# Attention in a one-core language-model tower: value products issued for two steps at a time, and GpSimd adding up both heads' denominators in query block 1

## The chip, the cores and the metric

The kernel runs on one core of one Trainium2 chip. The metric is the device time of one execution in microseconds; the median of three runs is taken. TensorE multiplies matrices into PSUM, VectorE (DVE), ScalarE (ACT) and GpSimd (POOL) work elementwise, SyncE (SP) issues the DMAs. Each engine works through its own instructions in order and waits on semaphores for the others.

## What is computed

A token embedding of 2048 tokens with 256 features, an attention layer and a feed-forward layer, each behind a layer norm and added to the stream. The change lies in the attention alone, which has 16 heads of 64 features:

```python
q = _rmsnorm((x @ Wq).reshape(B, T, H, D), q_rms_w)
k = _rmsnorm((x @ Wk).reshape(B, T, H, D), k_rms_w)
v = (x @ Wv).reshape(B, T, H, D)
gate = softplus(einsum('bthd,hd->bht', k, u_n) / sqrt(D))
bias = where(causal, -dist * omega_eff * gate, -inf)
scores = einsum('bihd,bjhd->bhij', q, k) / sqrt(D) + bias
attn = softmax(scores, axis=-1)
y = einsum('bhij,bjhd->bihd', attn, v).reshape(B, T, H * D) @ Wproj
```

## The kernel before

The kernel has three stages: embedding, norm and projections; attention; output projection and feed-forward. Attention takes heads in eight pairs. For each pair the 2048 queries come in four blocks of 512 (blocks 0 to 3), and for block b the keys come in 4(b+1) tiles of 128. One tile of keys against one block of queries, for both heads, is a step: 4 + 8 + 12 + 16 = 40 steps per pair (`STEPS`), numbered k. The last four steps of a block lie on the diagonal, are masked and narrow from 512 to 128 columns. A body of the loop on each engine covers two pairs (80 steps).

TensorE, per step and per head (`steps` of the tensor block): two score products (L1058, L1061; on the diagonal a mask product L1060 between them) into one of three PSUM banks, then one row-maximum product `max_unit` (L1009) for a block that comes some 20 steps later, in one of two PSUM banks. `max_unit` waits until VectorE has read the product two before it (`mx_read`). Behind both heads stand the value products of step k-2 (`pv`, L1026): for each head a 128x64 product of fp32 values with the fp32 probabilities, which run as two passes each; the two heads fill the two halves of the array's columns. In the steps of `misc_at` one more thing follows: either a row transpose (`transpose_rows`, L1012, steps 5, 21 and 33), which turns the negated maxima of 8 or 16 query rows into rows for the score product, or the sum products (L1038, steps 3, 7, 15 and 27), which add up a block's denominators over partitions with 64 columns of ones for each head.

ScalarE takes exp of each head's scores into a ring of ten fp32 buffers `PB` (L808), that is five steps. Behind sum products it takes logarithm and reciprocal (L788, L791) first.

The denominators are added up elementwise in `acc` by `add_up` (L409 for the first tile of a block, L412 for the others): head 0 on VectorE, head 1 on GpSimd.

VectorE, per step (`steps` of the vector block): two maximum reads (L1371, on the diagonal L1368), in steps 4, 20 and 32 the negation `negate` (L1377, L1380) that the row transpose one step later waits for, then the add of step k-1, then, in the step after sum products, the output product (L1391).

These lines of TensorE's step set the order of the work:

```python
1068                            e.wait_ge(mx_read, iv * (2 * NMAX) + (at - 1))
1069                            max_unit(m, mpar)
1070                    if not (isinstance(iv, int) and iv == 0 and k < 2):
1071                        pv(iv, k - 2)
1072                    for i, kind, upar, what in misc_at(iv, k):
1073                        misc(i, kind, iv, upar, what)
```

Of the kernel before, what the change touches and what calls it, by code (L numbers as in the profile page):

```python
# [20 lines left out]
P = 128  # L21
NT = T // P
NP = H // 2
BLK = 512
# [11 lines left out]
NC = 5  # L36
MAX_ROW = P - 1
S_RING, MX_RING, P_RING = 3, 2, 10
WST = 4


# [22 lines left out]
def tower(nc, x, tok_table, op_table, var_table, const_table, struct_table, special_table,  # L64
# [5 lines left out]
    with ctx:  # L70
# [3 lines left out]
        def sem(name):  # L74
            return ctx.enter_context(nc.semaphore(name))
# [91 lines left out]
        bts = sb("bts", [P, 2, 2, NSTEP], F32, att)  # L167
        mxp = sb("mxp", [P, 2, NB, 2 * TPB, NB], F32, att)
        nmf = sb("nmf", [P, 2, TPB, 2], F32, att)
        nm = sb("nm", [P, 2, 2, TPB], F16, att)  # L170
        carry = sb("carry", [P, NMAX], F32, att)
        mrow = sb("mrow", [2 * 2 * TPB, P], F16, att)
        ones = sb("ones", [P, D], F32, att)
# [87 lines left out]
        ld_v = [sem(f"ld_v_{c}") for c in range(NB)]  # L261
        s_done, exp_done, pv_done = sem("s_done"), sem("exp_done"), sem("pv_done")
        sums = [sem("sums_a"), sem("sums_b")]
        mx_done, mx_read = sem("mx_done"), sem("mx_read")
        nm_ready, mrow_in = sem("nm_ready"), sem("mrow_in")
        misc_done, misc_read = sem("misc_done"), sem("misc_read")
# [125 lines left out]

        block = ctx.enter_context(nc.Block())

        def add_up(e, eng, iv, k, hd):

            par, s_ = divmod(k, NSTEP)
            b, j = STEPS[s_]
            c0 = P * max(j - TPB * b, 0)
            done = iv * PER_BODY + k  # L400
            src = PB[:, (2 * k + hd) % P_RING, c0:]
            dst = acc[:, b % 2, hd, c0:]
            e.wait_ge(exp_done, done * 2 + hd + 1)
            if j == 0:

                if not (isinstance(iv, int) and iv == 0 and par == 0 and b < 2):
                    e.wait_ge(misc_done, sums_done(iv, par, b - 2) if b >= 2 else sums_done(iv, par - 1, b + 2))

                eng.tensor_tensor(dst, src, ones[:, 0:1].broadcast_to([P, BLK]), ALU.mult).then_inc(sums[hd], 1)  # L409
            else:  # L410
                e.wait_ge(sums[hd], done)
                eng.tensor_tensor(dst, dst, src, ALU.add).then_inc(sums[hd], 1)  # L412

        NCONST = 3 + 2 + H + NB

# [136 lines left out]
        def _(e):  # L552
# [94 lines left out]
            e.wait_ge(o_done, 2)  # L647
            def steps(iv, first, end):
                for k in range(first, end):
                    add_up(e, g, iv, k, 1)  # L650

            bodies(e, steps)
# [40 lines left out]
        def _(e):  # L693
# [99 lines left out]
            def steps(iv, first, end):  # L793
                for k in range(first, end):
                    par, s_ = divmod(k, NSTEP)
                    b, j = STEPS[s_]
                    c0 = P * max(j - TPB * b, 0)
                    q = iv * 2 + par
                    if s_ == 0:

                        a.activation(bts[:, par, :, :], BT[:, bass.ds(q * 2, 2), :], ACT.Copy).then_inc(ac, 1)
                        e.wait_ge(ac, q + 1)
                    for hd in range(2):
                        unit = 2 * k + hd
                        e.wait_ge(s_done, iv * (2 * PER_BODY) + unit + 1)
                        at_least(e, pv_done, iv * PER_BODY + ((unit - P_RING) // 2 + 1))
                        at_least(e, sums[hd], iv * PER_BODY + ((unit - P_RING) // 2 + 1))
                        a.activation(PB[:, unit % P_RING, c0:], s_bank(unit)[:, c0:], ACT.Exp,  # L808
                                     bias=bts[:, par, hd, s_:s_ + 1], scale=0.125).then_inc(exp_done, 1)
                    for i, kind, upar, what in misc_at(iv, k):  # L810
                        misc(i, kind, iv, upar, what)
# [104 lines left out]
        def _(e):  # L916
# [91 lines left out]
                q0 = BLK * b + P * qt  # L1008
                pe.matmul(dst, BM[:, hd, q0:q0 + P], A1[:, r, hd, BLK * c:BLK * c + n], start=True, stop=True).then_inc(mx_done, 1)  # L1009

            def transpose_rows(n):
                return pe.transpose(bank(MISC)[0:n, 0:P // 2].bitcast(F16), nm[:, 0:n // (2 * TPB), :, :].rearrange("p b h t -> p (b h t)"), ident16[:, :])  # L1012

            def pv(iv, k):
                par, s_ = divmod(k, NSTEP)
# [14 lines left out]
            def misc(i, kind, iv, upar, what):  # L1030
                e.wait_ge(misc_read, iv * NMISC + (i + 1))
                if kind == "row":
                    e.wait_ge(nm_ready, iv * 6 + (3 * upar + {(2,): 2, (3,): 3, (0, 1): 4}[what]))
                    transpose_rows(2 * TPB * len(what)).then_inc(misc_done, 1)
                else:
                    for hd in range(2):
                        e.wait_ge(sums[hd], iv * PER_BODY + (NSTEP * upar + BLOCK_END[what]))
                        last = pe.matmul(bank(MISC)[D * hd:D * (hd + 1), :], ones[:, :], acc[:, what % 2, hd, :], start=True, stop=True)  # L1038
                    last.then_inc(misc_done, 1)

            def steps(iv, first, end):
                for k in range(first, end):
# [10 lines left out]
                    for hd in range(2):  # L1053
# [8 lines left out]
                        if hd < len(units):  # L1062
# [4 lines left out]
                                e.wait_ge(ld_bm[MAXES[m][0]], iv * 32 + 16 * (at // NMAX) + 16)  # L1067
                            e.wait_ge(mx_read, iv * (2 * NMAX) + (at - 1))
                            max_unit(m, mpar)
                    if not (isinstance(iv, int) and iv == 0 and k < 2):  # L1070
                        pv(iv, k - 2)
                    for i, kind, upar, what in misc_at(iv, k):
                        misc(i, kind, iv, upar, what)

            e.wait_ge(consts, NCONST)
            e.wait_ge(ct_copied, 2)
# [4 lines left out]
                at_least(e, mx_read, m - 1)  # L1081
                max_unit(m, 0)
            e.wait_ge(nm_ready, 1)
            transpose_rows(2 * 2 * TPB).then_inc(misc_done, 2)
            bodies(e, steps)
            pv(LAST, PER_BODY - 2)
            pv(LAST, PER_BODY - 1)
# [109 lines left out]
        def _(e):  # L1197
# [157 lines left out]
            e.wait_ge(k_stored, 16 * (NT // 2))  # L1355
            e.wait_ge(v_stored[1], 16 * (NT // 2))
            e.wait_ge(c_stored, 16)
            v.memset(ones[:, :], 1.0).then_inc(o_done, 2)

            def max_read(m, r, count):  # L1360
# [32 lines left out]
            def steps(iv, first, end):  # L1393
                for k in range(first, end):
                    par, s_ = divmod(k, NSTEP)
                    units = list(max_units(iv, k))
                    for at, mpar, m in units:
                        max_read(m, mpar, iv * (2 * NMAX) + (at + 1))
                    last_pair = isinstance(iv, int) and iv == LAST and par == 1
                    if s_ in T_AT and not (last_pair and T_AT[s_] == (0, 1)):  # L1400
                        blocks = T_AT[s_]
                        reads = NMAX * par + LEAD + 2 * s_ + 2
                        if last_pair:
                            reads = min(reads, 2 * NMAX)
                        r = 1 - par if blocks == (0, 1) else par
                        rows = [i for i, use in enumerate(MISC_USES) if use[1] == "row" and use[0] <= k]
                        e.wait_ge(misc_done, iv * NMISC + (rows[-1] + 2 if rows else 1))
                        negate(r, blocks, iv * (2 * NMAX) + reads, iv * 8 + (dv0 + 2 + 4 * par + {4: 1, 20: 2, 32: 4}[s_]))
                    if not (isinstance(iv, int) and iv == 0 and k == 0):
                        add_up(e, v, iv, k - 1, 0)  # L1410
                    if k > 0:
                        for i, kind, upar, what in misc_at(iv, k - 1):
                            if kind == "sums":
                                output(iv, upar, what)

            bodies(e, steps)
            add_up(e, v, LAST, PER_BODY - 1, 0)
            output(LAST, 1, NB - 1)

            fd = Chain(ff_dve)  # L1420
# [123 lines left out]
```

## Time and profile before

| | us |
|---|---|
| median of three runs | 1173.09 (1172.34 to 1174.35) |
| span of the profiled execution | 1172.2 |
| TensorE busy in it | 1062.2 |
| VectorE busy | 941.9 |
| ScalarE busy | 662.1 |
| GpSimd busy | 599.2 |

The page gives for each engine the time in which it had an instruction at work. The chain that ended last follows, from the last instruction back, what each one waited for. In the timeline a line is one instruction or a run of equal ones, with its start, its duration and, in brackets, how long the engine was idle before it and who ended that. Matmuls are pipelined, so a matmul's duration is longer than the distance to the next one's start: the pace is read from starts. The value products appear as x4: two heads, two passes each.

### The profile page before, as it was taken

The numbers are of one execution on the slowest core, as the hardware profiler recorded it, in microseconds if no ns is written. First come the engines' busy times: TensorE is split into PE (matmuls) and PEld (weight loads), VectorE is DVE, ScalarE is ACT, GpSimd is POOL, SyncE is SP. The second block draws the span as 40 slices with busy tenths as digits, with TensorE's granted clock in tenths as the row PEclk, the third lists the DMA queues.
The fourth block names the chain that finished last, engine by engine and source line by source line (L and its number), as shares of the span: only waits on it lengthen the run. The fifth ranks groups of instructions, "written<-read, shape, count | busy, mean of one in ns | idle before, by whom it ended". The sixth has DMA issues, their size and how long they took to land.

```text
span 1172.2 us, 21634 instructions
## 1 busy us (share of the span) xinstructions
PE 1062.2 (91%) x5528; PEld 506.9 (43%) x5528; DVE 941.9 (80%) x2052; ACT 662.1 (56%) x1122; POOL 599.2 (51%) x480
## 2 busy tenths in 40 slices
PE   2599999825999999899999899999999999898997
PEld 1477777611333333233333333333333333397664
DVE  4789898756878988687988777988998997386798
ACT  3366666610555665456556456566566566555884
POOL 3789996500465455355455345545545545410354
PEclk9889999955999999999999999999999999999997
DMA  4134345363201301401401400220230110000002
GB/s 142 63 118 139 116 148 168 132 165 81 61 20 54 91 22 39 98 15 47 106 15 37 112 20 24 79 63 19 72 76 19 56 31 1 21 2 1 1 1 72
DMA packets 91590, 74.56 MB, mean 64 GB/s; under 512 B 9266, under 2 KB 86840, under 8 KB 91480
## 3 DMA queue, kind: packets, MB, share of 16 engines
q1 hardware_dynamic: 89944, 71.16, 21.3%
q0 software_dynamic: 1536, 2.11, 0.7%
q8 instruction: 47, 0.77, 0.3%
q14 instruction: 63, 0.52, 0.2%
HBM read 46.64 MB, written 27.61 MB: 63 GB/s over the span
## 4 chain that ended last, share of the span: by engine, by line
PE 75%; DVE 6%; issue 6%; DMA 4%; POOL 3%; ACT 3%; SPq 1%; DVEq 1%; ACTq 0%; POOLq 0%
PE PS L1026 24%; PE PS L1058 13%; PE PS L1009 10%; PE PS L1061 10%; PE PS L1105 4%; PE PS L931 4%; PE PS L1133 3%; PE PS L1038 2%; DMA qT_d<-STQ 2%; DMA E<-L_tok_special_table_dram,spec_ids 1%; PE PS L1144 1%; PE PS L1060 1%; DVE mxp L1371 1%; PE PS L939 1%; POOL KW L632 1%
## 5 line engine op out<-in xcount | busy, mean ns | idle before, releaser
L808 ACT ACTIVATE PB<-PS,bts 128x512 f32<-128x512 f32 (+3 forms) x640 | 383.1, 621 | 255.3 <-PE PS L1061 220.1
L412 POOL TENSOR_TENSOR acc<-acc,PB 128x512 f32<-128x512 f32 (+3 forms) x288 | 343.9, 1194 | 270.1 <-ACT PB L808 269.5
L1371 DVE TENSOR_REDUCE mxp<-PS 128x1 f32<-128x512 f32 x384 | 257.9, 686 | 93.8 <-PE PS L1009 92.5
L1026 PE MATMUL PS<-PB,V 128*64 128x512 f32 (+3 forms) x1280 | 304.5, 555 | 0.0
L1009 PE MATMUL PS<-A,BM 128*128 128x512 f16 (+3 forms) x640 | 229.4, 362 | 21.5 <-DMA BM<-qT_d 11.1
L1058 PE MATMUL PS<-B,A 128*128 128x512 f16 (+3 forms) x640 | 227.6, 356 | 12.8 <-issue 8.1
L412 DVE TENSOR_TENSOR acc<-acc,PB 128x512 f32<-128x512 f32 (+3 forms) x288 | 220.2, 765 | 16.7 <-ACT PB L808 15.6
L1061 PE MATMUL PS<-B,A 128*128 128x512 f16 (+3 forms) x640 | 224.4, 351 | 0.0
L1058 PEld LDWEIGHTS PS<-B,A 128*128 128x128 f16 x640 | 62.3, 97 | 248.0 <-ACT PB L808 165.0
L1368 DVE CUSTOM_DVE_ANT_0 PS<-PS,mask_m 128x128 f32<-128x128 f32 (+3 forms) x256 | 125.3, 495 | 21.3 <-issue 20.8
L1026 PEld LDWEIGHTS PS<-PB,V 128*64 128x64 f32 x1280 | 63.7, 135 | 108.5 <-issue 93.8
L1009 PEld LDWEIGHTS PS<-A,BM 128*128 128x128 f16 x640 | 63.2, 99 | 85.4 <-DVE mxp L1371 21.1
L409 POOL TENSOR_TENSOR acc<-PB,ones 128x512 f32<-128x512 f32 x32 | 33.6, 1050 | 128.6 <-ACT PB L808 128.6
L931 PE MATMUL PS<-wh,XH 128*128 128x512 f32 x192 | 82.5, 430 | 4.6 <-DVE QN L1306 3.4
L1061 PEld LDWEIGHTS PS<-B,A 128*128 128x128 f16 x640 | 63.2, 99 | 34.7 <-issue 1.4
L931 PE MATMUL PS<-wl,XH 128*128 128x512 f32 x192 | 77.8, 405 | 0.0
L931 PE MATMUL PS<-wh,XL 128*128 128x512 f32 x192 | 77.7, 405 | 0.0
L1060 PE MATMUL PS<-mask_s,identb 128*128 128x128 bf16 x256 | 56.6, 222 | 0.0
L632 POOL TENSOR_TENSOR KW<-KN,wqk 128x1024 f32<-128x1024 f32 x16 | 41.6, 2602 | 22.5 <-DVE KN L1306 22.0
L672 POOL TENSOR_TENSOR TL<-TT,TH 128x512 fp32r<-128x512 f32 x13 | 20.8, 1602 | 62.6 <-ACT TH L853 62.6
L931 PEld LDWEIGHTS PS<-wh,XH 128*128 128x128 f32 x192 | 37.7, 196 | 13.2 <-issue 4.7
L931 PEld LDWEIGHTS PS<-wh,XL 128*128 128x128 f32 x192 | 37.3, 194 | 9.2
(199 smaller groups left out, 1421.0 us busy)
## 6 DMA issues: line engine op xcount, KB each, us to landing
v_d<-VS SPq DMA_DIRECT2D x16, 512.0 KB, 2.6
qT_d<-STQ SPq DMA_DIRECT2D x8, 1024.0 KB, 6.0
kT_d<-STK SPq DMA_DIRECT2D x8, 1024.0 KB, 6.3
B<-qT_d SPq DMA_DIRECT2D x32, 256.0 KB, 3.6
A<-kT_d SPq DMA_DIRECT2D x32, 256.0 KB, 2.8
V<-v_d SPq DMA_DIRECT2D x32, 256.0 KB, 3.2
A<-kT_d SPq DMA_DIRECT2D x8, 512.0 KB
BM<-qT_d SPq DMA_DIRECT2D x32, 128.0 KB, 5.3
```

The lines of the kernel that those rows point to most:

```text
L412: eng.tensor_tensor(dst, dst, src, ALU.add).then_inc(sums[hd], 1)
L632: g.tensor_tensor(KW[:, :, :], KN[:, :, :], wqk[:, :].rearrange("p (o d) -> p o d", o=1).broadcast_to([P, H, D]), ALU.mult).then_inc(kw_re ...
L808: a.activation(PB[:, unit % P_RING, c0:], s_bank(unit)[:, c0:], ACT.Exp, bias=bts[:, par, hd, s_:s_ + 1], scale=0.125).then_inc(exp_done, 1)
L931: last = pe.matmul(dst[:, ck, :], xs[:, r, half, :], ws[:, half, m, 512 * ck:512 * (ck + 1)], start=k == 0, stop=k == 5)
L1009: pe.matmul(dst, BM[:, hd, q0:q0 + P], A1[:, r, hd, BLK * c:BLK * c + n], start=True, stop=True).then_inc(mx_done, 1)
L1026: last = pe.matmul(o_bank(b)[rows, c0:], V[:, j, rows], PB[:, (2 * k + hd) % P_RING, c0:], start=j == 0, stop=j == block_tiles(b) - 1)
L1058: pe.matmul(dst, A1[:, par, hd, keys], B1[:, hd, queries], start=True, stop=False)
L1060: pe.matmul(dst[:, 0:P], identb[:, :], mask_s[:, :], start=False, stop=False)
L1061: pe.matmul(dst, A2[:, hd, keys], B2[:, hd, queries], start=False, stop=True).then_inc(s_done, 1)
L1105: last = pe.matmul(bank(t % 2)[:, 0:C], xs[:, t % 2, pair, :], ws[:, pair, :], start=k == 0 and pair == 0, stop=k == 2 and pair == NP - 1)
L1368: v.tensor_tensor_reduce(out=src, in0=src, in1=mask_m[:, BLK - n:], scale=1.0, scalar=3 * NEG, op0=ALU.add, op1=ALU.max, accum_out=to).the ...
L1371: v.tensor_reduce(to, src, AX.X, ALU.max).then_inc(mx_read, 1)
```

## The change

Value products are issued in odd steps only, for the two steps k-3 and k-2 together, and thus one step later than before for every even step. Row transposes come ahead of them in their step, sum products behind them as before. The row transpose now always has 128 rows of maxima, the unused ones set to zero once, so that it has the full 128-column form. VectorE's adds for head 0 are made in odd steps only, for steps k-1 and k, so that the odd step's add comes ahead of the next step's maximum reads. In query block 1 (steps 4 to 11) GpSimd makes the adds of both heads, and a third semaphore counts them; `added` tells which semaphore and which count stand for a step's add.

```diff
+PV_GROUP = 2
+POOL_BLOCKS = (1,)
...
-        nm = sb("nm", [P, 2, 2, TPB], F16, att)
+        nm = sb("nm", [P, P // (2 * TPB), 2, TPB], F16, att)
...
+        def on_pool(s_, hd):
+            return hd == 1 or STEPS[s_][0] in POOL_BLOCKS
+
+        def added(iv, k, hd):
+
+            par, s_ = divmod(k, NSTEP)
+            same = [x for x in range(NSTEP) if on_pool(x, hd) == on_pool(s_, hd)]
+            s = sums[1] if hd == 1 else sums_pool_a if on_pool(s_, hd) else sums[0]
+            return s, iv * (2 * len(same)) + (len(same) * par + same.index(s_) + 1)
...
             else:
-                e.wait_ge(sums[hd], done)
-                eng.tensor_tensor(dst, dst, src, ALU.add).then_inc(sums[hd], 1)
+                e.wait_ge(*added(iv, k - 1, hd))
+                eng.tensor_tensor(dst, dst, src, ALU.add).then_inc(added(iv, k, hd)[0], 1)
...
                 for k in range(first, end):
+                    if STEPS[k % NSTEP][0] in POOL_BLOCKS:
+                        add_up(e, g, iv, k, 0)
                     add_up(e, g, iv, k, 1)
...
-                        at_least(e, sums[hd], iv * PER_BODY + ((unit - P_RING) // 2 + 1))
+                        at_least(e, *added(iv, k - P_RING // 2, hd))
...
-            def transpose_rows(n):
-                return pe.transpose(bank(MISC)[0:n, 0:P // 2].bitcast(F16), nm[:, 0:n // (2 * TPB), :, :].rearrange("p b h t -> p (b h t)"), ident16[:, :])
+            def transpose_rows():
+                return pe.transpose(bank(MISC)[:, 0:P // 2].bitcast(F16), nm[:, :, :, :].rearrange("p b h t -> p (b h t)"), ident16[:, :])
...
-                    if not (isinstance(iv, int) and iv == 0 and k < 2):
-                        pv(iv, k - 2)
-                    for i, kind, upar, what in misc_at(iv, k):
-                        misc(i, kind, iv, upar, what)
+                    uses = misc_at(iv, k)
+                    for i, kind, upar, what in uses:
+                        if kind == "row":
+                            misc(i, kind, iv, upar, what)
+                    if k % PV_GROUP == PV_GROUP - 1:
+                        for before in range(PV_GROUP + 1, 1, -1):
+                            if not (isinstance(iv, int) and iv == 0 and k < before):
+                                pv(iv, k - before)
+                    for i, kind, upar, what in uses:
+                        if kind == "sums":
+                            misc(i, kind, iv, upar, what)
...
+            e.wait_ge(bt_ready, NB)
+            ch.wait(e)
+            v.memset(nm[:, 2:, :, :], 0.0)
             v.memset(ones[:, :], 1.0).then_inc(o_done, 2)
...
-                    if not (isinstance(iv, int) and iv == 0 and k == 0):
-                        add_up(e, v, iv, k - 1, 0)
+                    if k % PV_GROUP == PV_GROUP - 1:
+                        for at in range(k - PV_GROUP + 1, k + 1):
+                            if STEPS[at % NSTEP][0] not in POOL_BLOCKS:
+                                add_up(e, v, iv, at, 0)
```

## Rows read from the trace of the kernel before

**Rows 1.** The page: busy time of engines, chain that ended last by engine and line

```profile
PE 1062.2 (91%) x5528; PEld 506.9 (43%) x5528; DVE 941.9 (80%) x2052; ACT 662.1 (56%) x1122; POOL 599.2 (51%) x480
...
PE 75%; DVE 6%; issue 6%; DMA 4%; POOL 3%; ACT 3%; SPq 1%; DVEq 1%; ACTq 0%; POOLq 0%
PE PS L1026 24%; PE PS L1058 13%; PE PS L1009 10%; PE PS L1061 10%; PE PS L1105 4%; PE PS L931 4%; PE PS L1133 3%; PE PS L1038 2%; DMA qT_d<-STQ 2%; DMA E<-L_tok_special_table_dram,spec_ids 1%; PE PS L1144 1%; PE PS L1060 1%; DVE mxp L1371 1%; PE PS L939 1%; POOL KW L632 1%
```

**Rows 2.** Stretches: busy us (instructions) of each engine in one pair, granted clock

```profile
core 0: us, PE busy (x) PEld busy (x) DVE busy (x) ACT busy (x) POOL busy (x), PEclk, DMA share, GB/s
387.00:477.00 90.00, 90.00 (x456) 30.84 (x455) 77.96 (x198) 53.48 (x92) 47.80 (x42) 1.00 0.21 56
```

**Rows 3.** Chain in order of time, steps 15 and 16: start, us, what

```profile
415.18 1.01 PE PS L1026 x4
416.19 0.86 PE PS L1038 x4
417.05 0.32 PE PS L1058
417.37 0.22 PE PS L1061
```

**Rows 4.** Timeline of step 18: start, us, engine, line, operation, out<-in

```profile
421.80 0.39 PE L1058 MATMUL PS<-B,A 128*128 128x512 f16 x1
...
422.24 0.38 PE L1009 MATMUL PS<-A,BM 128*128 128x512 f16 x1
...
422.60 1.33 ACT L808 ACTIVATE PB<-PS,bts 128x512 f32<-128x512 f32 x2 [1.07 <-PE PS L1061]
422.66 1.34 DVE L1371 TENSOR_REDUCE mxp<-PS 128x1 f32<-128x512 f32 x2 [0.46 <-PE PS L1009]
...
422.89 0.38 PE L1009 MATMUL PS<-A,BM 128*128 128x512 f16 x1
...
423.91 0.68 DVE L412 TENSOR_TENSOR acc<-acc,PB 128x512 f32<-128x512 f32 x1
424.11 1.61 POOL L412 TENSOR_TENSOR acc<-acc,PB 128x512 f32<-128x512 f32 x1 [0.78 <-ACT PB L808]
...
424.21 0.39 PE L1058 MATMUL PS<-B,A 128*128 128x512 f16 x1
```

**Rows 5.** Timeline of steps 5 to 7: a product behind its read, an add behind GpSimd's

```profile
393.40 0.68 DVE L1371 TENSOR_REDUCE mxp<-PS 128x1 f32<-128x512 f32 x1
...
394.14 0.10 PEld L1009 LDWEIGHTS PS<-A,BM 128*128 128x128 f16 x1 [0.45 <-DVE mxp L1371]
...
398.47 1.27 POOL L412 TENSOR_TENSOR acc<-acc,PB 128x512 f32<-128x512 f32 x1 [1.19 <-ACT PB L808]
...
398.57 1.72 DVE L412 TENSOR_TENSOR acc<-acc,PB 128x512 f32<-128x512 f32 x1
```

**Rows 6.** Groups by shape: full-width adds, count, busy us, mean ns, idle before

```profile
L412 POOL TENSOR_TENSOR acc<-acc,PB 128x512 f32<-128x512 f32 x192 | 265.1, 1381 | 203.0 <-ACT PB L808 202.8
...
L412 DVE TENSOR_TENSOR acc<-acc,PB 128x512 f32<-128x512 f32 x192 | 171.3, 892 | 12.0 <-ACT PB L808 11.6
```

**Rows 7.** Timeline: first score products of steps 24, 25 and 26

```profile
434.72 0.39 PE L1058 MATMUL PS<-B,A 128*128 128x512 f16 x1
...
436.55 0.39 PE L1058 MATMUL PS<-B,A 128*128 128x512 f16 x1
...
438.16 0.39 PE L1058 MATMUL PS<-B,A 128*128 128x512 f16 x1
```

**Rows 8.** Timeline of steps 32 and 33: first score, negation, GpSimd's add, row transpose

```profile
453.16 0.39 PE L1058 MATMUL PS<-B,A 128*128 128x512 f16 x1
...
455.39 0.24 DVE L1377 TENSOR_REDUCE nmf<-mxp 128x8 f32<-128x8 f32 x2
455.46 1.26 POOL L412 TENSOR_TENSOR acc<-acc,PB 128x512 f32<-128x512 f32 x1 [0.78 <-ACT PB L808]
...
455.67 1.16 DVE L1380 TENSOR_SCALAR nm<-nmf 128x8 f16<-128x8 f32 x2
...
457.82 0.22 PE L1012 MATMUL PS<-ident,nm 128*16 128x128 f16 x1
```

**Rows 9.** Timeline of step 16, behind sum products: first score, exponentials

```profile
416.98 0.39 PE L1058 MATMUL PS<-B,A 128*128 128x512 f16 x1
...
418.34 1.25 ACT L808 ACTIVATE PB<-PS,bts 128x512 f32<-128x512 f32 x2
```

More of the change, by code:

```diff
@@ L263, in tower @@
         sums = [sem("sums_a"), sem("sums_b")]
+        sums_pool_a = sem("sums_pool_a")
         mx_done, mx_read = sem("mx_done"), sem("mx_read")
@@ L407, in add_up @@
                     e.wait_ge(misc_done, sums_done(iv, par, b - 2) if b >= 2 else sums_done(iv, par - 1, b + 2))
-                eng.tensor_tensor(dst, src, ones[:, 0:1].broadcast_to([P, BLK]), ALU.mult).then_inc(sums[hd], 1)
+                eng.tensor_tensor(dst, src, ones[:, 0:1].broadcast_to([P, BLK]), ALU.mult).then_inc(added(iv, k, hd)[0], 1)
             else:
-                e.wait_ge(sums[hd], done)
-                eng.tensor_tensor(dst, dst, src, ALU.add).then_inc(sums[hd], 1)
+                e.wait_ge(*added(iv, k - 1, hd))
+                eng.tensor_tensor(dst, dst, src, ALU.add).then_inc(added(iv, k, hd)[0], 1)
         NCONST = 3 + 2 + H + NB
@@ L1033, in misc @@
                     e.wait_ge(nm_ready, iv * 6 + (3 * upar + {(2,): 2, (3,): 3, (0, 1): 4}[what]))
-                    transpose_rows(2 * TPB * len(what)).then_inc(misc_done, 1)
+                    transpose_rows().then_inc(misc_done, 1)
                 else:
                     for hd in range(2):
-                        e.wait_ge(sums[hd], iv * PER_BODY + (NSTEP * upar + BLOCK_END[what]))
+                        e.wait_ge(*added(iv, NSTEP * upar + BLOCK_END[what] - 1, hd))
                         last = pe.matmul(bank(MISC)[D * hd:D * (hd + 1), :], ones[:, :], acc[:, what % 2, hd, :], start=True, stop=True)
@@ L1083, in _ @@
             e.wait_ge(nm_ready, 1)
-            transpose_rows(2 * 2 * TPB).then_inc(misc_done, 2)
+            transpose_rows().then_inc(misc_done, 2)
             bodies(e, steps)
@@ L1416, in _ @@
             bodies(e, steps)
-            add_up(e, v, LAST, PER_BODY - 1, 0)
             output(LAST, 1, NB - 1)
```

## The prediction, made before the changed kernel ran

> **What bounds the kernel now.** I read the page's busy shares and its chain first. TensorE works 91% of the span and carries 75% of the chain that ended last; value products (L1026), score products (L1058, L1061) and row-maximum products (L1009) lead it [rows 1]. Then the table by stretches: in one head pair of the attention stage (90 us) TensorE shows 90.00 us busy at a granted clock of 1.00 and VectorE 78 us [rows 2]. So attention, eight pairs from about 291 to 1016 us, goes at TensorE's pace, and VectorE has some 12 us of room per pair. Everything the change touches lies there. The chain in order of time then shows what a step costs, the timeline where VectorE and GpSimd stand in it.
>
> I call the first score product of an even step 0. In a full-width step today a product of 512 columns takes 0.217 us (M2 at 422.89 against M1 at 422.24, three products on), and a step lasts 2.41 us (424.21 - 421.80) [rows 4]. Two of its six 512-column products are row maxima, called M1 and M2 here, and M3 and M4 in the odd step; R1 to R4 are VectorE's reads of them, A1 and A2 its two adds for head 0.
>
> **What grouping saves.** The value products of one step take 1.01 us when scores follow and precede, and the next score takes 0.32 instead of 0.22 [rows 3]. Where the sum products, which use the same 64-column form, come right behind, they cost only 0.86 for the same four passes [rows 3]. So a value pair right behind another costs 0.86 and saves 1.01 - 0.86 = 0.15, and one 0.32 becomes 0.22: 0.25 us for each merge. There are 20 merges per pair, 5.0 us. The three row transposes now have the full 128-column form and stand ahead of the value products, which spares each a change of form of its own, taken at 0.1: together 5.3 us per pair, 42 in all, if TensorE is never kept waiting. A two-step cycle of full width is then 2 x 2.41 - 0.25 = 4.57 us.
>
> **What it moves on VectorE.** Today one add stands behind the two reads of each step. Afterwards both adds of two steps stand behind the odd step's reads, and so ahead of R1 of the next cycle. There are only two maximum banks: M3 waits until R1 is done. Today value products lie between each pair of steps. Afterwards nothing lies between the even step and the odd one: M3 is due at 1.74 us (six products behind M1 at 0.44) and R1 ends at 0.86 + 0.68 = 1.54 (422.66 - 421.80; a read alone takes 0.68 [rows 5]) [rows 4]. With the 0.06 that such a product takes to start behind its read (394.14 against 393.40 + 0.68) [rows 5], the slack is 0.13 us. That product of 394.14 did stand still for its read [rows 5].
>
> **Who blocks the adds.** GpSimd's add and VectorE's add exclude each other: the GpSimd add from 398.47 to 399.74 made VectorE's add of 398.57 take 1.72 us instead of 0.68, ending 0.55 behind it [rows 5]; the other way round, VectorE's add of 423.91 made GpSimd's take 1.61 [rows 4]. Means of 0.89 and 1.38 us contain such waits [rows 6]. The Trainium skill, page SBUF — State Buffer, section "Who interferes with whom", has the rule that speaks against this change: an instruction of VectorE with two SBUF inputs and one of GpSimd that reads SBUF exclude each other, and the second blocks fully. Were the port shared in halves instead, each meeting would cost A2 about 0.6 rather than 1.1, and the sum below would be some 25 us lower; rows 5 side with the rule.
>
> Now a full-width cycle, by rows 4. Reads start 0.61 apart at best. R1 0.86, R2 1.51, R3 2.16, R4 2.81 (each 0.42 behind its product), A1 3.42. The exponentials of the second head end at 2.13 (422.60 + 1.33 - 421.80) and, the odd step starting 1.30 later, at 3.43; GpSimd starts 0.17 behind them (424.11): its even add runs 2.30 to 3.57, its odd one can start at 3.60. A1 therefore waits until 3.57 or just fits, and holds the lock to about 3.96 to 4.0. A2 needs A1's result (4.1 at the earliest), and by then GpSimd has waited since 3.60: it gets the lock, to 5.23. A2 ends at 5.78 to 5.94, the next R1 starts at 5.70 to 5.86, and its M3 can start at 6.45 to 6.61. So this circuit (reads, A1, GpSimd's add, A2) takes 4.7 to 4.9 us, against 4.57 for TensorE. What TensorE waits is the circuit less its own cycle:
> - full-width cycles without extras: 0.15 to 0.3; I take 0.3 per pair for all of steps 30 to 35, as the transposes below give VectorE time there.
> - cycles 0-1, 12-13 and 24-25, whose value products belong to the narrow end of the block before: TensorE's cycle is short. Steps 24 and 25 take 1.83 and 1.61 [rows 7], less 0.25 is 3.2; with the same working the others are 3.4 and 3.5. The wide adds now fall into these. Waits 1.4, 1.2 and 1.5: 4.1 per pair.
> - cycles 16-17 and 28-29: the even step also has the output product of the block before, one more 0.61 on VectorE: 0.6 each, 1.2 per pair.
> - the diagonal ends 20-23 and 36-39, narrow on TensorE, not on VectorE's reads: by the same walk 1.0 and 0.7, 1.7 per pair.
> - cycles 2-3, 14-15 and 26-27 end with sum products (0.86 us), time in which VectorE catches up; block 1 (steps 4 to 11) has no VectorE adds. Both 0.
>
> That is 7.3 us per pair. Each is bounded by 0 below (A2 ahead of GpSimd's add; a wait can't gain) and by about 20% more above, if A1 too meets much of an add. I take the walk, as rows 4 and 5 have its every duration.
>
> **Waits that are moved.** The row transpose at step 33 now stands 1.0 us earlier, ahead of the value products. It is due at 2.6 us after step 32 starts. VectorE's two scalings behind the maxima end at 456.83, which is 3.67 after 453.16, as they wait for GpSimd's add [rows 8]: TensorE waits 1.1 us (between 0 and 1.3). At step 5 the same scaling would come at 2.45; GpSimd's add for head 0, new there, starts at 1.36 + 0.67 + 0.17 = 2.2 by the exponential's delay behind sum products [rows 9] and holds until 3.24: 0.6 (0 to 0.8). At step 21 the maxima are narrow: 0.1. Together 1.8 per pair. Behind sum products ScalarE takes logarithm and reciprocal first, so the first exponential ends at 2.03 [rows 9]; the odd step's second score needs its bank at 1.95 and today has 1.0 us of value products ahead of it. 0.14 x 4 = 0.6 per pair.
>
> **Costed at nothing.** GpSimd takes head 0 of block 1: per pair 8 adds more, in that block 16 adds, ten of at most 1.27 us [rows 5] and six narrower, some 17 us against 17 us of steps (five at 2.41, three narrower); five steps of probability buffers (11 us) cover the lag, and without that cover it would cost about 1 us per pair. VectorE loses 6 us per pair off the path. Value products of even steps come one step later; the loads that wait for them count odd steps, except the next pair's keys, wanted some 40 us later, so the DMA queue of SyncE sees nothing. The one memset of the transposes' input is 0.1 us, once, ahead of the loop.
>
> **Sum.** Per pair 7.3 + 1.8 + 0.6 = 9.7 lost, 5.3 won: 4.4 slower, times seven is 31. In the last pair no next head is prepared, so VectorE has no reads after step 19 and step 33 has no transpose: about 4.3 lost there against 5.3, 1 won. 1172.2 of span + 30 = 1202; the median of the runs is 0.9 above the span, so **1203 us**.
>
> **The rivals.**
> - *Faster: TensorE keeps its cycle.* If A2 gets the lock ahead of GpSimd's odd add, or reads run far enough ahead, the 7.3 vanish; the moved waits stay: 5.3 - 2.4 = 2.9 per pair, 23 us: 1150. With those gone too, 1131. For it: 90.00 of 90 us are TensorE's, and VectorE's sum has 12 us of room. Against it: A2 must wait for A1, and GpSimd is waiting by then. It decides from 0.83 us: A1 and A2 have 5.55 - 3.42 = 2.13 us, 1.3 for themselves and the rest for the lock. By the Trainium skill, TensorEngine Tiling, "Key Properties", each change of tiling form drains the engine, which alone would give the 42 us; rows 3 show that drain, and a timeline without idle TensorE would bear it out. Chance 0.26.
> - *No change:* the waits come to 5.3 per pair, about half of what I walked. 1173, within 0.2% (about what a measurement of this kernel can tell from no change). Chance 0.08.
> - *The merge saves nothing* (the second value pair pays its own start), losses as walked: 1203 + 40 = 1243. Against it stand the sum products at 0.86. Chance 0.04.
> - My forecast, 1188 to 1219 (waits 20% either way): 0.62.
>
> Faster 0.26, same 0.08, slower 0.66. The range for 8 in 10 must reach into the faster case: 1148 to 1219.
>
> **What would show it.** In the profile after: four value products' passes in one piece of 1.87 us (right for the merge). GpSimd's add between two VectorE adds, the second about 1.6 long. TensorE idle before L1009's new line, released by VectorE's reads, over 40 us in all, largest in steps 2, 14 and 26; idle before the transposes, 8 to 14 us. Busy TensorE in a pair falls by 5 us either way. If that idle time stays under 15 us, my lock circuit is wrong and the time is near 1150.

## The result, and the profile after

The changed kernel takes 1211.5 us (median of four runs, 1211.1 to 1212.5) against 1172.7 of the kernel before on the same chip: 1.033 times as long, 95% interval 1.032 to 1.035. That is 38.8 us more, where 30 were forecast. Its profiled execution has a span of 1209.7 us.

The page of the profile after, busy time and the chain by engine, answers to [rows 1]:

```profile
PE 1048.0 (87%) x5528; PEld 532.2 (44%) x5528; DVE 961.3 (79%) x1989; ACT 647.7 (54%) x1122; POOL 658.5 (54%) x544
...
PE 51%; DVE 19%; issue 15%; DMA 4%; ACT 4%; POOL 3%; DVEq 2%; SPq 1%; ACTq 0%; POOLq 0%
```

TensorE has 14 us less to do and yet the end comes later. VectorE's share of the chain has gone from 6 to 19%, and that of "issue" (time in which an engine waited for nothing that the profile shows) from 6 to 15%. The stretch of one head pair, the second as in [rows 2]:

```profile
core 0: us, PE busy (x) PEld busy (x) DVE busy (x) ACT busy (x) POOL busy (x), PEclk, DMA share, GB/s
388.50:482.60 94.10, 87.48 (x453) 34.13 (x451) 80.68 (x188) 51.56 (x92) 54.54 (x48) 1.00 0.20 52
```

The pair has grown from 90 to 94 us, TensorE is idle in 6.6 of them, and the clock is full. The waits of TensorE by what released them (us in total, times, longest):

```profile
PE PS L1024 <- DVE mxp L1396: 35.4, 54, 3.4
PE PS L1024 <- DVE mxp L1393: 18.2, 20, 2.2
PE PS L1027 <- DVE nm L1405: 12.0, 15, 1.4
```

In the kernel before, the first two of these were 6.6 and 3.2 us and the third 1.4. So maximum products now wait 54 us for VectorE's reads, and the row transposes 12 us for its scaling. The groups by shape say what happened to the adds, beside 1381 and 892 ns of [rows 6]:

```profile
L425 POOL TENSOR_TENSOR acc<-acc,PB 128x512 f32<-128x512 f32 x224 | 303.0, 1362 | 185.8 <-ACT PB L823 181.1
L425 DVE TENSOR_TENSOR acc<-acc,PB 128x512 f32<-128x512 f32 x160 | 187.9, 1174 | 11.9 <-ACT PB L823 8.2
```

VectorE's add has become a third longer in the mean, as the timeline at steps 13 to 15 shows:

```profile
419.24 0.69 DVE L422 TENSOR_TENSOR acc<-PB,ones 128x512 f32<-128x512 f32 x1
...
419.59 1.46 POOL L425 TENSOR_TENSOR acc<-acc,PB 128x512 f32<-128x512 f32 x1 [0.26 <-ACT PB L823]
...
419.96 1.64 DVE L425 TENSOR_TENSOR acc<-acc,PB 128x512 f32<-128x512 f32 x1
...
421.52 1.87 DVE L1396 TENSOR_REDUCE mxp<-PS 128x1 f32<-128x512 f32 x3
...
422.25 0.10 PEld L1024 LDWEIGHTS PS<-A,BM 128*128 128x128 f16 x1 [1.42 <-DVE mxp L1396]
422.25 0.39 PE L1024 MATMUL PS<-A,BM 128*128 128x512 f16 x1 [0.92 <-DVE mxp L1396]
```

A1 runs unhindered. GpSimd's add waits for it, and A2 waits for GpSimd's: 1.64 us, to 421.60. R1 comes behind it, at 421.52, and M3 stands still until R1 has read its bank: its weights (PEld) for 1.42 us, the product for 0.92. The merge itself, in the chain in order of time:

```profile
404.86 1.87 PE PS L1041 x8
406.73 0.86 PE PS L1053 x4
407.58 0.32 PE PS L1073
```

Two steps' value products are one piece of 1.87 us, which is 1.01 + 0.86 of [rows 3].

### The profile page after: what moved, and what is told of

Same layout as the page of the kernel before. It is cut to its first block, busy times and chain, and to the rows that moved or that the text cites. A ratio compares the mean times of both kernels' runs of the same rounds, so it can differ in the third digit from the quotient of the medians.

```text
span 1209.7 us, 21634 instructions
## 1 busy us (share of the span) xinstructions
PE 1048.0 (87%) x5528; PEld 532.2 (44%) x5528; DVE 961.3 (79%) x1989; ACT 647.7 (54%) x1122; POOL 658.5 (54%) x544
## 4 chain that ended last, share of the span: by engine, by line
PE 51%; DVE 19%; issue 15%; DMA 4%; ACT 4%; POOL 3%; DVEq 2%; SPq 1%; ACTq 0%; POOLq 0%
PE PS L1041 14%; PE PS L1024 8%; PE PS L1073 7%; DVE mxp L1396 6%; PE PS L1076 5%; DVE acc L425 4%; PE PS L946 4%; PE PS L1127 4%; PE PS L1155 3%; PE PS L1053 2%; DMA qT_d<-STQ 2%; DVE acc L422 1%; DMA E<-L_tok_special_table_dram,spec_ids 1%; PE PS L1166 1%; DVE mxp L1393 1%
## 5 line engine op out<-in xcount | busy, mean ns | idle before, releaser
L823 ACT ACTIVATE PB<-PS,bts 128x512 f32<-128x512 f32 (+3 forms) x640 | 369.8, 622 | 280.3 <-PE PS L1076 249.3
L425 POOL TENSOR_TENSOR acc<-acc,PB 128x512 f32<-128x512 f32 (+3 forms) x344 | 394.8, 1160 | 229.6 <-ACT PB L823 222.5
L1396 DVE TENSOR_REDUCE mxp<-PS 128x1 f32<-128x512 f32 x384 | 254.3, 686 | 121.8 <-PE PS L1024 112.4
L1041 PE MATMUL PS<-PB,V 128*64 128x512 f32 (+3 forms) x1280 | 272.5, 547 | 0.2
L425 DVE TENSOR_TENSOR acc<-acc,PB 128x512 f32<-128x512 f32 (+3 forms) x232 | 234.3, 1010 | 17.0 <-ACT PB L823 11.3
L1041 PEld LDWEIGHTS PS<-PB,V 128*64 128x64 f32 x1280 | 78.7, 137 | 119.6 <-issue 75.4
L422 POOL TENSOR_TENSOR acc<-PB,ones 128x512 f32<-128x512 f32 x40 | 41.2, 1039 | 149.7 <-ACT PB L823 149.7
L803 ACT ACTIVATE lnr<-PS 128x512 f32<-128x512 f32 x32 | 19.1, 598 | 71.0 <-PE PS L1053 71.0
```

Source lines behind the costliest of these rows:

```text
L425: eng.tensor_tensor(dst, dst, src, ALU.add).then_inc(added(iv, k, hd)[0], 1)
L1041: last = pe.matmul(o_bank(b)[rows, c0:], V[:, j, rows], PB[:, (2 * k + hd) % P_RING, c0:], start=j == 0, stop=j == block_tiles(b) - 1)
L1396: v.tensor_reduce(to, src, AX.X, ALU.max).then_inc(mx_read, 1)
```

## Experiments

All were timed in three groups of runs, each on one chip and each beside the kernel before (1172.1 to 1173.2). Every ratio below is to the kernel before in the same group, with its 95% interval. The table has the length of each cycle in the second pair, in us, from the first score product of one even step to that of the next in the timeline. A column has the number of its experiment; "merged" is the cycle of before less 0.25. e4 has no column; its one cycle that differs much is named in its text.

```
steps  before merged after   e1    e2    e3    e5    e6    e8    e9   e11   e12
 0- 1   3.71   3.46   3.45  3.45  3.45  3.71  3.45  3.45  3.45  3.45  3.45  3.45
 2- 3   4.62   4.37   5.99  5.46  5.06  5.56  5.99  5.31  4.91  4.62  4.62  4.62
 4- 5   3.74   3.49   4.28  4.28  4.28  3.74  3.54  4.27  3.54  3.54  3.55  3.55
 6- 7   5.69   5.44   5.26  5.26  5.26  6.10  5.80  5.26  6.00  6.00  5.79  6.41
 8- 9   4.72   4.47   4.55  4.55  4.55  4.72  4.55  4.55  4.55  4.55  4.55  4.55
10-11   3.66   3.41   3.92  3.92  3.92  3.79  3.92  3.92  3.92  3.66  3.66  3.66
12-13   3.70   3.45   3.44  3.44  3.44  3.70  3.44  3.44  3.44  3.44  3.44  3.44
14-15   5.62   5.37   6.47  5.52  5.37  6.04  6.47  5.52  5.37  5.37  5.52  5.37
16-17   4.82   4.57   4.71  4.71  4.71  4.82  4.71  4.71  4.71  4.71  4.71  4.71
18-19   4.82   4.57   5.08  4.56  4.74  4.82  5.08  4.56  4.74  4.74  4.56  4.75
20-21   4.45   4.20   4.26  4.17  4.25  4.45  4.19  4.17  4.18  4.18  4.13  4.17
22-23   3.66   3.41   4.22  3.83  3.82  4.12  4.29  3.82  3.82  3.65  3.65  3.80
24-25   3.44   3.19   3.22  3.22  3.22  3.43  3.22  3.22  3.22  3.22  3.22  3.22
26-27   5.47   5.22   6.60  5.65  5.21  5.90  6.60  5.64  5.21  5.21  5.64  5.21
28-29   4.71   4.46   4.65  4.65  4.65  4.72  4.65  4.65  4.65  4.65  4.65  4.65
30-31   4.82   4.57   5.15  4.56  4.81  4.82  5.15  4.56  4.82  4.81  4.56  4.82
32-33   4.81   4.56   5.76  4.84  5.75  4.82  4.73  5.75  4.51  4.51  4.51  4.64
34-35   4.66   4.41   4.44  4.44  4.45  4.76  4.97  4.44  4.93  4.93  4.79  4.80
36-37   4.62   4.37   4.51  4.36  4.36  4.62  4.36  4.36  4.36  4.36  4.36  4.36
38-39   3.82   3.57   4.13  4.02  4.02  3.90  4.27  4.02  4.02  3.71  3.71  3.71
pair   89.57  84.57  94.09 88.90 89.33 92.54 93.38 89.65 88.35 87.32 87.08 87.89
```

### e1: GpSimd's adds one column wide

```diff
-                eng.tensor_tensor(dst, src, ones[:, 0:1].broadcast_to([P, BLK]), ALU.mult).then_inc(added(iv, k, hd)[0], 1)
+                eng.tensor_tensor(dst, src, ones[:, 0:1].broadcast_to([P, BLK]), ALU.add if eng is nc.gpsimd else ALU.mult).then_inc(added(iv, k, hd)[0], 1)
...
+                if eng is nc.gpsimd:
+                    dst, src = acc[:, b % 2, hd, c0:c0 + 1], PB[:, (2 * k + hd) % P_RING, c0:c0 + 1]
                 eng.tensor_tensor(dst, dst, src, ALU.add).then_inc(added(iv, k, hd)[0], 1)
```

(A block's first operation keeps its width, but on GpSimd it adds the ones instead of multiplying by them.) The kernel leaves out most of the denominators of head 1, and in block 1 of both heads.

> The changed kernel, but each GpSimd add takes one column instead of the tile's width, so most of GpSimd's part of the denominators is left out; the first add of each block keeps its width. Theory (VectorE's two adds meet a whole GpSimd add in between, and the next maximum read, and TensorE behind it, waits): the lock waits of 7.3 us and the blocked negations of 1.7 us per pair go; 0.6 us of late exponentials and 0.5 us of narrow reads in steps 10 and 11 stay. 1211.5 - 9.0 x 7.5 = about 1144 us, below the kernel before. Rival (the late, grouped value products themselves keep TensorE waiting): no relief from GpSimd, 1190 us or more.

It takes 1168.6 us, 0.996 times the kernel before (0.995 to 0.997). The groups by shape:

```profile
L427 DVE TENSOR_TENSOR acc<-acc,PB 128x512 f32<-128x512 f32 x160 | 110.6, 691 | 15.4 <-ACT PB L825 11.9
L427 POOL TENSOR_TENSOR acc<-acc,PB 128x1 f32<-128x1 f32 x344 | 92.0, 268 | 471.8 <-ACT PB L825 469.7
```

VectorE's add is back at 0.69 us. The pair falls by 5.2 us and the whole by 43. So meeting GpSimd's adds does cost more than the change's whole loss, but 25 us less is won back than expected: 4.3 us per pair above the merged cycle have another cause. They stand in cycles 2, 10, 22 and 38 (2.5 us), whose score products are narrow, in 26 (0.4), and in 4 and 32 (1.1), which have row transposes.

### e2: VectorE adds in each step again

```diff
-                    if k % PV_GROUP == PV_GROUP - 1:
-                        for at in range(k - PV_GROUP + 1, k + 1):
-                            if STEPS[at % NSTEP][0] not in POOL_BLOCKS:
-                                add_up(e, v, iv, at, 0)
+                    if not (isinstance(iv, int) and iv == 0 and k == 0) and STEPS[(k - 1) % NSTEP][0] not in POOL_BLOCKS:
+                        add_up(e, v, iv, k - 1, 0)
...
+            add_up(e, v, LAST, PER_BODY - 1, 0)
```

> The changed kernel, but VectorE makes one add per step again, that of the step before, as in the kernel before; value products stay grouped, block 1 stays on GpSimd. Theory: the even step's add starts at 2.1 us, ahead of GpSimd's at 2.3, the odd one at 3.9, so the next cycle's first read is on time in full-width cycles; of 7.3 us per pair some 2 stay, in the short cycles. 1211.5 - 5.3 x 7.5 = about 1172 us. Rival (grouping the value products is the cost, whatever the adds do): 1200 us or more.

1170.8 us, 0.9986 (0.9975 to 0.9997): the time is as expected, the places are not. With the adds spread, the merge's gain and its remaining waits cancel: cycles 14 and 26 are at the merged time, but the full-width ones (18, 30), whose reads were to be on time, at 4.74 and 4.81, near that of before. In cycle 30 the odd step's add still meets one of GpSimd:

```profile
446.72 1.70 DVE L425 TENSOR_TENSOR acc<-acc,PB 128x512 f32<-128x512 f32 x1
...
448.34 0.68 DVE L1396 TENSOR_REDUCE mxp<-PS 128x1 f32<-128x512 f32 x1
...
449.07 0.09 PEld L1024 LDWEIGHTS PS<-A,BM 128*128 128x128 f16 x1 [0.54 <-DVE mxp L1396]
```

The add takes 1.70 us instead of 0.69, and the read and the product behind it come late.

### e3: the order of VectorE's adds alone, on the kernel before

```diff
-                    if not (isinstance(iv, int) and iv == 0 and k == 0):
-                        add_up(e, v, iv, k - 1, 0)
+                    if k % 2 == 1:
+                        for at in (k - 1, k):
+                            add_up(e, v, iv, at, 0)
...
-            add_up(e, v, LAST, PER_BODY - 1, 0)
```

> The kernel before, with VectorE's adds of two steps made together in the odd step; value products stay in every step, head 1 alone on GpSimd. Theory: the circuit takes 4.7 to 4.9 us against a TensorE cycle of 4.82, and 1.0 us of value products between the even and the odd step gives the reads slack, so only the short cycles at the start of blocks lose, 0.2 to 0.5 us each: 1177 us (1173 to 1183). Rival (the order of the adds alone makes the loss): 1200 us or more.

1195.0 us, 1.019 (1.017 to 1.021): a miss, as 22 us instead of 5 go. Two adds ahead of R1 cost even where value products lie between all steps. Five cycles (2, 6, 14, 22, 26) carry 2.7 of the 3.0 us per pair. TensorE's waits:

```profile
PE PS L1009 <- DVE mxp L1371: 14.2, 38, 1.4
...
PE PS L1009 <- DVE mxp L1368: 10.6, 20, 1.3
```

They sum to 24.8 us against 9.8 in the kernel before.

### e4: block 1 on GpSimd alone, on the kernel before

```diff
+POOL_BLOCKS = (1,)
...
+                    if STEPS[k % NSTEP][0] in POOL_BLOCKS:
+                        add_up(e, g, iv, k, 0)
                     add_up(e, g, iv, k, 1)
...
-                    if not (isinstance(iv, int) and iv == 0 and k == 0):
+                    if not (isinstance(iv, int) and iv == 0 and k == 0) and STEPS[(k - 1) % NSTEP][0] not in POOL_BLOCKS:
                         add_up(e, v, iv, k - 1, 0)
```

Adds and value products stay in each step.

> The kernel before, with the denominators of block 1 of both heads added up by GpSimd and nothing else changed. Theory: it hides, since five steps of buffers cover GpSimd's lag and VectorE has room: 1172 us (1169 to 1175). Rival (GpSimd, with 16 adds in 17 us, falls behind and holds the exponentials): 1 us or more per pair, 1180 us or more.

1173.7 us, 1.0015 (1.0002 to 1.0028), as expected. The move costs 0.2 to 3.3 us by that interval. The profile has it in cycle 6, which takes 6.06 us in the second pair instead of 5.69.

### e5: the row transposes behind the value products again

```diff
-                    for i, kind, upar, what in uses:
-                        if kind == "row":
-                            misc(i, kind, iv, upar, what)
                     if k % PV_GROUP == PV_GROUP - 1:
                         ...
                     for i, kind, upar, what in uses:
-                        if kind == "sums":
-                            misc(i, kind, iv, upar, what)
+                        misc(i, kind, iv, upar, what)
```

> The changed kernel, but row transposes stand behind the value products again, as in the kernel before. Theory (in steps 5 and 33 TensorE waits 0.65 and 1.2 us for the negated maxima, which are ready 1 us later than the transpose is due): 1211.5 - 0.65 x 8 - 1.2 x 7 = 1198 us. Rival (VectorE is late anyhow, and the time saved at the transpose is lost at the next maximum product): 1208 us or more.

1204.8 us, 1.027 (1.025 to 1.029): 6.7 us won, half of what was expected. Cycles 4 and 32 fall by 0.74 and 1.03, but 6 and 34 grow by 0.54 and 0.53, which leaves 0.70 for the pair, an estimated 5 us in all. In the profiles the first and the last pair also win 1.3 and 1.5 us in cycle 2, which has no transpose; the last section comes back to that. The timeline of the changed kernel at step 5 and of e5 at the same place:

```profile
400.42 0.82 DVE L1405 TENSOR_SCALAR nm<-nmf 128x8 f16<-128x8 f32 x1
...
401.29 0.23 PE L1027 MATMUL PS<-ident,nm 128*128 128x128 f16 x1 [0.58 <-DVE nm L1405]
...
402.70 0.38 PE L1024 MATMUL PS<-A,BM 128*128 128x512 f16 x1
```

```profile
398.24 0.82 DVE L1401 TENSOR_SCALAR nm<-nmf 128x8 f16<-128x8 f32 x1
...
399.27 0.23 PE L1027 MATMUL PS<-ident,nm 128*128 128x128 f16 x1
...
399.57 0.67 DVE L1392 TENSOR_REDUCE mxp<-PS 128x1 f32<-128x512 f32 x1
...
400.30 0.39 PE L1024 MATMUL PS<-A,BM 128*128 128x512 f16 x1 [0.37 <-DVE mxp L1392]
```

The same slow scaling holds up both. Where the transpose doesn't wait for it, the next maximum product waits for the read that is queued behind it on VectorE.

### e6: GpSimd's odd add waits for VectorE's second

```diff
                     if STEPS[k % NSTEP][0] in POOL_BLOCKS:
                         add_up(e, g, iv, k, 0)
+                    elif k % PV_GROUP == PV_GROUP - 1:
+                        e.wait_ge(*added(iv, k, 0))
                     add_up(e, g, iv, k, 1)
```

> The changed kernel, but in odd steps outside block 1 GpSimd's add also waits for VectorE's add of the same step, so that it can't come between VectorE's two adds. Theory (GpSimd's add between the two adds is most of what separates 1211.5 from the 1168.6 with GpSimd's adds of one column): 1183 us, the rest being the transposes' waits and A1 behind the even add. Rival (the length and place of VectorE's own adds, or any GpSimd add in the neighbourhood): 1200 us or more.

1176.8 us, 1.003 (1.0015 to 1.0043), 6 us below what was expected: one wait on GpSimd takes back 35 of the 39 us, with no work left out. The timeline of the cycle that was shown above for the changed kernel:

```profile
412.67 0.69 DVE L422 TENSOR_TENSOR acc<-PB,ones 128x512 f32<-128x512 f32 x1
...
413.39 0.69 DVE L425 TENSOR_TENSOR acc<-acc,PB 128x512 f32<-128x512 f32 x1
...
414.00 1.88 DVE L1398 TENSOR_REDUCE mxp<-PS 128x1 f32<-128x512 f32 x3
...
414.36 2.62 POOL L425 TENSOR_TENSOR acc<-acc,PB 128x512 f32<-128x512 f32 x2 [1.59 <-ACT PB L825]
...
414.74 0.10 PEld L1026 LDWEIGHTS PS<-A,BM 128*128 128x128 f16 x1 [0.47 <-DVE mxp L1398]
```

A2 now follows A1 at once, GpSimd's two adds run while VectorE reads, and the weights of M3 wait 0.47 us for R1 instead of 1.42. The full-width cycles 18 and 30 come to 4.56 us, the 4.57 worked out for TensorE alone.

### e8: adds in each step and transposes behind

```diff
                     for i, kind, upar, what in uses:
-                        if kind == "sums":
-                            misc(i, kind, iv, upar, what)
+                        misc(i, kind, iv, upar, what)
...
-                    if k % PV_GROUP == PV_GROUP - 1:
...
+                        add_up(e, v, iv, k - 1, 0)
```

These are the edits of e2 and e5 together.

> The changed kernel with one VectorE add per step again, as in the run that gave 1170.8, and with row transposes behind the value products again. Theory: its cycles at steps 4 and 32, 0.54 and 0.94 us above the kernel before, lose the transposes' waits: 1170.8 - 0.65 x 8 - 1.2 x 7 = 1157 us. Rival (those waits give VectorE time that it needs): 1166 us or more.

1163.5 us, 0.9925 (0.991 to 0.994): half the expected further gain, by the same giving back in cycles 6 and 34.

### e9: narrow cycles not grouped

e8, and in four cycles the value products go out step by step:

```diff
+                    apart = s_ - s_ % 2 in (2, 10, 22, 38)
+                    for before in ((2,) if apart else (3, 2) if k % 2 == 1 else ()):
+                        if not (isinstance(iv, int) and iv == 0 and k < before):
+                            pv(iv, k - before)
...
-                    if k % PV_GROUP == PV_GROUP - 1:
...
```

> As the run beside it with one add per step and transposes behind, but in the cycles at steps 2, 10, 22 and 38, the narrow ends of the blocks, the value products of the two steps stand apart again, one pair in each step. Theory (in narrow steps the two maximum banks bind: the odd step's product waits for a read that has no value products ahead of it): these cycles, 0.44, 0.26, 0.16 and 0.20 us above the kernel before, return to its times, 1.06 x 7.5 = 8 us less: 1149 us. Rival (those cycles are bound by VectorE's work whatever TensorE's order): 1157 us.

1154.6 us, 0.984 (0.981 to 0.986), 6 us above what was expected, as e8, from which it starts, had come out 6.5 above its own expectation. Cycles 2, 10 and 22 are back at the times of before, 38 is 0.1 below. Cycle 10 is the plainest, as block 1 has no adds on VectorE. The changed kernel and e9 there:

```profile
412.35 0.38 PE L1024 MATMUL PS<-A,BM 128*128 128x512 f16 x1
...
412.77 1.89 DVE L1396 TENSOR_REDUCE mxp<-PS 128x1 f32<-128x512 f32 x3 [1.34 <-PE PS L1024]
412.84 0.38 PE L1024 MATMUL PS<-A,BM 128*128 128x512 f16 x1
...
413.52 0.39 PE L1024 MATMUL PS<-A,BM 128*128 128x512 f16 x1
```

```profile
402.15 0.38 PE L1024 MATMUL PS<-A,BM 128*128 128x512 f16 x1
402.46 1.08 PE L1041 MATMUL PS<-PB,V 128*64 128x512 f32 x4
...
403.65 0.38 PE L1024 MATMUL PS<-A,BM 128*128 128x512 f16 x1
```

R1 starts on time, 0.42 behind its product, and VectorE had stood idle for 1.34 us before it; M3 is ready before the read's 0.70 us are over and starts 0.05 behind it, at 413.52. In e9 the value products fill that gap.

### e11: GpSimd's wait, transposes behind, narrow cycles not grouped

```diff
+                    elif k % PV_GROUP == PV_GROUP - 1:
+                        e.wait_ge(*added(iv, k, 0))
...
+                    apart = s_ - s_ % 2 in (2, 10, 22, 38)
+                    for before in ((2,) if apart else (3, 2) if k % 2 == 1 else ()):
...
```

The wait of e6 and the order of e9 on TensorE, with VectorE's adds as in the change.

> The changed kernel with three edits together: GpSimd's odd-step add waits for VectorE's as in the run that gave 1176.8, row transposes stand behind the value products, and value products stand apart in the cycles at steps 2, 10, 22 and 38. Theory (the three costs lie in different cycles and nearly add up): 1176.8 less 1.3 us per pair for the narrow cycles and 0.6 net for the transposes, about 1162 us; against one add per step (1154.6) it wins 0.2 us each at steps 18 and 30 and loses 0.4 at step 26. Rival (the costs stand in for each other): 1170 us or more.

1151.2 us, 0.9805 (0.979 to 0.982), 11 us better than expected. The two cures add up: cycles 18 and 30 are at 4.56 and cycles 2, 10, 22 and 38 at e9's times. Cycles 4, 6, 32 and 34 win 1.1 us per pair over e6 where 0.6 was put down; that makes up some 4 of the 11 us, and the rest was not traced. It is the fastest of all, 22 us below the kernel before and 60 below the change; its interval overlaps that of e9. No work of the attention is left out, but two parts of the change are taken back: the place of the row transposes, and the grouping in four cycles of twenty.

### e12: e9 with block 1 back on VectorE

```diff
-POOL_BLOCKS = (1,)
+POOL_BLOCKS = ()
```

> The kernel that took 1154.6 us, but with head 0 of block 1 added up by VectorE again. Theory (the move is worth little by itself, but with the shorter TensorE cycle VectorE needs the room in steps 4 to 11): 0.2 to 0.5 us per pair slower there, 1157 us. Rival (GpSimd's add for head 0 at step 4, which holds back the negation, costs more than the room is worth): 1151 us or less.

1160.7 us, 0.989 (0.988 to 0.991). So under the grouped cycle the move to GpSimd is worth 6 us, of which cycles 6 and 22 show 0.41 and 0.15 in the second pair.

## Why the prediction was right or wrong

**The sign and the place** were right. Per pair 4.4 us of loss were forecast and 4.5 measured (94.09 - 89.57). By places, with one merge per cycle taken off, cycles 0 to 3, 12 to 15 and 24 to 27 were to lose 0.9, 0.7 and 1.0 us and lost 1.11, 0.59 and 0.91. TensorE's idle time ahead of maximum products is longest where it was expected, in the second pair 1.28, 0.92 and 1.22 us in steps 3, 15 and 27. Part of this agreement is luck. Without GpSimd's adds (e1) 0.58 of the 1.11 stays, and some 0.4 us above the merged cycles in each of the diagonal ends 20 to 23 and 36 to 39, which came to 0.87 and 0.70 where 1.0 and 0.7 were put down to the lock. Cycles 16 and 28, put at 0.6 each, stand only 0.14 and 0.19 above the merged cycle; the full-width cycles 18 and 30, of which 0.3 in all was expected, 0.51 and 0.58.

**The merge**: 0.25 a cycle. Measured 0.26, 0.26 and 0.22 in cycles 0, 12 and 24, and 0.26 in the full-width ones once GpSimd waits (e6).

**The lock circuit**: the mechanism was right, its term mis-sized. GpSimd's add does get between A1 and A2, and a semaphore that forbids it gives back 4.4 us per pair, GpSimd's adds made narrow 5.2; the sum had 7.3. By the Trainium skill, SBUF — State Buffer, "Who interferes with whom", an instruction of VectorE with two SBUF inputs and one of GpSimd that reads SBUF exclude each other. The trace agrees: A2 took 1.64 us and ended 0.55 behind GpSimd's add (421.60 against 421.05).

**What the sum left out**: 4.3 us per pair stay above the merged cycle in e1, where 2.4 were put down for moved waits. The step that failed is "Today value products lie between each pair of steps. Afterwards nothing lies between": its slack of 0.13 us was worked out for full-width steps only. In a narrow step M3 comes up earlier while R1 still takes 0.7, so it waits even with an idle VectorE. "Block 1 has no VectorE adds. Both 0" failed there: cycle 10 lost 0.26 instead of winning 0.25. The two misses have opposite signs, and that is why 4.4 came so near.

**The moved transposes**: 12.0 us of idle time, inside the 8 to 14 named; 1.4 of it stands ahead of the attention, as in the kernel before, and 9.6 at steps 5 and 33. But as a cost the move is worth an estimated 5 us in e5, and 7.3 by e8 against e2, and not 13.5. The step that failed is counting their wait as lost in full: the read behind the same scaling would have been late anyway.

**The last pair** was to win 1 us and lost 3.2 up to step 38; cycle 2 alone lost 3.3, some 1.5 of it at a lower clock (last section). The walk took the order of the two engines there to be as in the other pairs. The timeline of the last pair has GpSimd's add at 972.00, 0.01 us ahead of A1:

```profile
972.00 0.99 POOL L425 TENSOR_TENSOR acc<-acc,PB 128x384 f32<-128x384 f32 x1
972.01 1.52 DVE L422 TENSOR_TENSOR acc<-PB,ones 128x512 f32<-128x512 f32 x1
...
973.63 0.72 POOL L425 TENSOR_TENSOR acc<-acc,PB 128x256 f32<-128x256 f32 x1 [0.64 <-ACT PB L823]
973.64 1.12 DVE L425 TENSOR_TENSOR acc<-acc,PB 128x384 f32<-128x384 f32 x1
...
975.50 0.41 PE L1024 MATMUL PS<-A,BM 128*128 128x512 f16 x1 [2.08 <-DVE mxp L1393]
...
976.59 2.98 PE L1041 MATMUL PS<-PB,V 128*64 128x512 f32 x8
```

Both adds are held up, and TensorE stands still for 2.08 us; the second pair's wait there is 1.28. The first pair does the same (2.15 us of standstill, cycle 2 at 7.74 us). The third pair loses 1.5 us more than the second in cycles 2 to 7. Its cause was not tried; the traces show TensorE there at a granted clock of 0.51 from 501.4 to 508.2 us, behind a standstill of 3.45 us, and in the kernel before at 0.54 from 484.5 to 488.0, behind one of 3.03. These three make up most of the difference between forecast and result. In the profiles the attention, from its first score product to its last sum product, takes 39.4 us longer, 9.6 more than the sum had (7 x 4.4 - 1): 4.2 for the last pair, 2.7 for the first, 1.7 for the third, and 0.1 to 0.3 for each of the others. The other stages take 1.9 us less, which no run explains.

**GpSimd's block 1 at nothing** was nearly right alone (e4). In the changed kernel it is a gain that wasn't counted: 6 us by e12, tried in the order of e9.

**Busy TensorE** was to fall by 5 us in a pair and fell by 2.5 (90.00 to 87.48), though the merge won what it should. A product is recorded as 0.38 us long and follows at 0.22, so a wait under 0.16 us doesn't show as idle time. That reading of the difference was not tested.

Of the rivals, "TensorE keeps its cycle" is what e6 and e11 come near to in full-width steps. In the cycle of the change that is shown above A2 did not get ahead.

## What to carry to other kernels

Before two pieces of work on the bound engine are joined, look at what the gap between them covered: here the value products between two steps were the time in which VectorE read a bank, and joining them pays only where the other products are wide enough to cover that read. Two dependent adds in a row on VectorE leave a place for a waiting add of GpSimd; one semaphore that holds GpSimd back until the second is done was worth 35 us here. A wait that is moved off one instruction is won only if nothing else is queued behind the same late producer.

## What the runs showed of the hardware that was not expected

After the standstill of 2.08 us in the last pair TensorE's granted clock fell. The windows around it, with columns as above:

```profile
972.10:973.50 1.40, 1.32 (x13) 0.87 (x11) 1.40 (x1) 0.90 (x3) 0.89 (x1) 1.00 0.10 18
973.50:975.50 2.00, 0.00 (x0) 0.00 (x0) 1.90 (x6) 0.33 (x2) 0.72 (x1) 1.00 0.91 280
975.50:978.00 2.50, 2.50 (x9) 0.98 (x11) 2.33 (x7) 0.37 (x1) 0.46 (x1) 0.55 0.46 133
978.00:980.30 2.30, 2.30 (x10) 0.60 (x6) 0.13 (x1) 0.00 (x0) 0.00 (x0) 0.75 0.00 0
980.30:985.00 4.70, 4.13 (x26) 1.80 (x25) 3.57 (x9) 3.67 (x7) 2.61 (x3) 1.00 0.00 0
```

It is 1.00 up to the end of the standstill, 0.55 in the 2.5 us behind it (near the lower level of 1.2 GHz, half of 2.4) and full again by 980.3. The eight passes of value products took 2.98 us there against 1.73 in the second pair, where a standstill of 1.28 us left the clock at 1.00. The first pair shows the same fall, to 0.60, behind a standstill of 2.15 us.

The length of the standstill does not decide it alone. e5 has the same wait in the last pair, 2.08 us for the same read, and the clock stays full:

```profile
966.80:968.80 2.00, 0.00 (x0) 0.00 (x0) 1.90 (x6) 0.36 (x2) 0.72 (x1) 1.00 0.95 303
968.80:971.30 2.50, 2.46 (x15) 1.04 (x17) 2.40 (x7) 0.37 (x1) 0.46 (x1) 1.00 0.41 111
```

Its eight passes took 1.72 us, and its cycle 6.78 us against 8.25. So the lower clock cost the changed kernel 1.5 us in this cycle, and the longer wait (2.08 - 1.28) the other 0.8 of the 2.3 us by which the cycle exceeds that of the second pair. In the first pair, too, e5 stands still for 2.41 us at a clock of 1.00, and its cycle 2 takes 6.44 us against 7.74. Why the clock fell in the one run and not in the other is not shown.
